# Constant bf16 products on TensorE at stage openings, ahead of the first routed blocks and behind the last

### What does this kernel compute?

```python
x = x + attn_a16(_layernorm(x))       # L0a: 32 heads of 16, 8 key heads, RoPE, causal
x = x + lora_ffn(_layernorm(x))       # L0f: x @ W_up.T + rank-8 delta of the top-1 of 4 experts
x = x + one_head(_layernorm(x))       # L0b: one head of 128, no mask
x = x + lora_ffn(_layernorm(x))       # L0g
x = x + attn_a128(_layernorm(x))      # L1a: 32 heads of 128, 8 key heads, RoPE, causal
x = x + routed_ffn(_layernorm(x))     # L1f: 4 of 16 experts per token, and a shared expert
x = x + attn_a16(_layernorm(x))       # L1b
x = x + routed_ffn(_layernorm(x))     # L1g, the last one
return x

def _layernorm(x, axis=-1, eps=1e-05):
    m = jnp.mean(x, axis=axis, keepdims=True)
    v = jnp.var(x, axis=axis, keepdims=True)
    return (x - m) / jnp.sqrt(v + eps)
```

### What was edited?

A helper issues n bf16 products of the identity with 512 columns of a constant tile, into a PSUM bank whose content is not needed at that point; no one waits for them and nothing reads them. It is called in six functions: ahead of each row's transposes in the 16-wide attention (4); at the opening (14), ahead of the second row (5) and of the first large product (9) in the dense feed-forward; at the opening (12) and ahead of each row (2) in the single head; at the opening (12) and ahead of each row (5) in the 128-wide attention; at the opening (30 in L1f, 12 in L1g), ahead of each row (4), ahead of each of the first three blocks (12) and, in L1f alone, behind the last block (120) in the routed feed-forward. The wait for a block's gathered tokens moves behind the wait for its bank, with the 12 products between the two.

```diff
--- before.py
+++ after.py
@@ -177,6 +177,12 @@
     for k in range(KC):
         mm = pe.transpose(g.bank(4 + t % 2)[:, k * P:(k + 1) * P], n.xn[:, t % n.depth, k * P:(k + 1) * P], g.ident[:, :])
     mm.then_inc(n.turned, 1)
+
+
+def keep_busy(pe, g, bank, n):
+
+    for _ in range(n):
+        pe.matmul(g.bank(bank), g.ident_b[:, :], g.ones[:, :].bitcast(BF16)[:, 0:HALF], start=True, stop=True)
 
 
 def turned_row(g, t):
@@ -615,6 +621,7 @@
                     mm.then_inc(a.stackT_ready, 1)
 
                 def turn_row(t):
+                    keep_busy(pe, g, 6, 4)
                     if t >= 2:
                         pe.wait_ge(a.xT_ready, t - 1)
                     ln_turn(pe, g, ln, t)
@@ -950,10 +957,13 @@
 
             @block.tensor
             def _(pe):
+                keep_busy(pe, g, 3, 14)
                 ln_turn(pe, g, ln, 0)
                 pe.wait_ge(loaded, 48)
                 for t in range(NT + 2):
                     if t + 1 < NT:
+                        if t == 0:
+                            keep_busy(pe, g, 3, 5)
                         ln_turn(pe, g, ln, t + 1)
                     if t < NT:
                         pe.wait_ge(xT_ready, t + 1)
@@ -966,6 +976,8 @@
                         if t >= 3:
                             pe.wait_ge(added, t - 2)
                         tile = slice(t * P, (t + 1) * P)
+                        if t == 0:
+                            keep_busy(pe, g, 3, 9)
                         pe.wait_ge(w_split, 1)
                         pe.wait_ge(x_split, t + 1)
                         for k in range(KC):
@@ -1096,7 +1108,9 @@
 
             @block.tensor
             def _(pe):
+                keep_busy(pe, g, 7, 12)
                 for t in range(NT):
+                    keep_busy(pe, g, 7, 2)
                     if t >= 2:
                         pe.wait_ge(xT_ready, t - 1)
                     ln_turn(pe, g, ln, t)
@@ -1540,10 +1554,12 @@
                     else:
                         pe.wait_ge(lin_ready, LIN[held])
 
+                keep_busy(pe, g, 0, 12)
                 for s in PE_STEPS:
                     if s[0] in PRODUCTS:
                         bank_free(s)
                     if s[0] == "x":
+                        keep_busy(pe, g, 0, 5)
                         if s[1] >= 2:
                             pe.wait_ge(x_split, s[1] - 1)
                         ln_turn(pe, g, ln, s[1])
@@ -1924,7 +1940,9 @@
 
             @block.tensor
             def _(pe):
+                keep_busy(pe, g, 0, 12 if out is not None else 30)
                 for t in range(NT):
+                    keep_busy(pe, g, 0, 4)
                     if t >= 2:
                         pe.wait_ge(x_split, t - 1)
                     ln_turn(pe, g, ln, t)
@@ -2001,11 +2019,13 @@
                     shared_down(t)
 
                 def turn_block(b):
-                    pe.wait_ge(xb_loaded[b % XRING], 16 * (b // XRING + 1))
                     if b >= 2:
                         pe.wait_ge(b_split, b - 1)
                     else:
                         pe.wait_ge(added, NT)
+                    if b < XRING:
+                        keep_busy(pe, g, 4 + b % 2, 12)
+                    pe.wait_ge(xb_loaded[b % XRING], 16 * (b // XRING + 1))
                     for k in range(KC):
                         mm = pe.transpose(g.bank(4 + b % 2)[:, k * P:(k + 1) * P], xb[:, b % XRING, k * P:(k + 1) * P],
                                           g.ident[:, :])
@@ -2057,6 +2077,8 @@
                         down(b - 1)
                     if b < NB:
                         turn_z(b)
+                if out is None:
+                    keep_busy(pe, g, 0, 120)
 
             @block.vector
             def _(dve):
```

### What does the profiler show before the change?

The page is one execution under the profiler, slowest core; times in us unless marked ns, Lnnn a source line. Parts: engine busy times, 40 slices in busy tenths (PEclk is TensorE's granted clock), DMA queues, the critical chain, the costliest instruction groups (busy, mean ns, idle before and its releaser), DMA issues. The chain is left out here.

```text
span 2717.3 us, 42184 instructions
## 1 busy us (share of the span) xinstructions
PE 2524.1 (93%) x14582; PEld 1765.4 (65%) x14582; DVE 1908.8 (70%) x3384; ACT 1498.0 (55%) x2530; POOL 875.7 (32%) x816
## 2 busy tenths in 40 slices
PE   7899989879999999999999998899868999898996
PEld 5445446758888888888888875566545444455664
DVE  6888634558777867777777778677677887376775
ACT  4777832325555555555555542566547778335663
POOL 2100114245434343434344320355411001114553
PEclk9899989889999999999999998999988999999998
DMA  4000000010000000100000003988820000149888
GB/s 178 1 1 1 1 21 1 1 51 16 24 16 24 24 20 21 28 16 24 16 24 20 17 1 141 333 214 203 186 101 1 1 1 2 64 178 300 199 196 217
DMA packets 68719, 196.24 MB, mean 72 GB/s; under 512 B 8960, under 2 KB 9728, under 8 KB 63392
## 3 DMA queue, kind: packets, MB, share of 16 engines
q1 hardware_dynamic: 47456, 144.25, 15.6%
q0 software_dynamic: 21056, 49.30, 9.6%
HBM read 153.14 MB, written 40.37 MB: 71 GB/s over the span
## 5 line engine op out<-in xcount | busy, mean ns | idle before, releaser
L1489 ACT ACTIVATE L1a_ph<-single 128x512 fp32r<-128x512 f32 (+3 forms) x384 | 174.4, 490 | 180.9 <-PE single L1574 180.2
L1480 ACT ACTIVATE L1a_probs<-pair,L1a_least 128x128 f32<-128x128 f32 (+7 forms) x256 | 190.1, 745 | 73.3 <-DVE L1a_least L1623 72.2
L1629 DVE TENSOR_TENSOR L1a_pl<-single,L1a_ph 128x512 fp32r<-128x512 f32 (+3 forms) x384 | 199.5, 549 | 42.9 <-ACT L1a_ph L1489 42.3
L1645 DVE SCALAR_TENSOR_TENSOR x<-single,L1a_rinv,x 128x512 f32<-128x512 f32 x256 | 189.4, 745 | 56.9 <-PE single L1230 56.6
L1457 POOL TENSOR_TENSOR L1a_swapped<-L1a_swapped,L1a_sin 128x512 f32<-128x512 f32 x80 | 129.2, 1615 | 301.0 <-ACT L1a_swapped L1521 301.0
L1623 DVE TENSOR_REDUCE L1a_least<-pair 128x1 f32<-128x128 f32 (+7 forms) x256 | 190.6, 750 | 42.7 <-PE pair L1563 42.1
L825 DVE TENSOR_REDUCE L0a_least<-single 128x1 f32<-128x512 f32 (+3 forms) x304 | 186.4, 657 | 37.3 <-PE single L647 19.7
L825 DVE TENSOR_REDUCE L1b_least<-single 128x1 f32<-128x512 f32 (+3 forms) x304 | 186.2, 657 | 37.2 <-PE single L647 18.1
L528 ACT ACTIVATE L0a_probsT<-pair 128x896 f32<-128x896 f32 (+2 forms) x192 | 149.0, 811 | 59.3 <-PE pair L667 47.2
L528 ACT ACTIVATE L1b_probsT<-pair 128x896 f32<-128x896 f32 (+2 forms) x192 | 149.0, 811 | 58.4 <-PE pair L667 46.2
L1574 PE MATMUL single<-ident,L1a_probs 128*128 128x128 f32 x1152 | 169.0, 274 | 0.4 <-ACT L1a_probs L1480 0.4
(11 more groups left out here) (537 smaller groups left out, 7015.6 us busy)
## 6 DMA issues: line engine op xcount, KB each, us to landing
L1f_wd<-in_L1f_w SPq DMA_DIRECT2D x48, 512.0 KB, 4.4
L1g_wd<-in_L1f_w SPq DMA_DIRECT2D x48, 512.0 KB, 4.4
L1a_raw<-in_L1a_w SPq DMA_DIRECT2D x80, 256.0 KB, 2.6
L1f_store<-in_L1f_w SPq DMA_DIRECT2D x16, 1024.0 KB, 8.1
L1g_store<-in_L1f_w SPq DMA_DIRECT2D x16, 1024.0 KB, 8.9
sum<-L0a_pad_row SPq DMA_DIRECT2D x2, 2304.0 KB, 17.0
sum<-x SPq DMA_DIRECT2D x16, 256.0 KB, 3.5
x<-sum SPq DMA_DIRECT2D x16, 256.0 KB, 6.4
```

What stands on the lines that cost most here:

```text
L1480: act.activation(probs[:, u % 2, 0:n], g.pair[u % 2][:, 0:n], ACT.Exp, bias=least[:, u % 4:u % 4 + 1], scale=-1.0, accum_out=rsum[:, h % 2 ...
L1489: act.activation(p_tile(ph, u, i), turned_bank(u, i), ACT.Copy).then_inc(p_high, 1)
L1629: dve.tensor_tensor(p_tile(pl, u, i), turned_bank(u, i), p_tile(ph, u, i).bitcast(F32), ALU.subtract)\
L1645: dve.scalar_tensor_tensor(out=g.x[:, t, :], in0=aux_bank(("O", h, t)), scalar=rinv[:, h % 2, t:t + 1], in1=g.x[:, t, :], op0=ALU.mult, op ...
```

### What were the times without the change?

| what | value |
|---|---|
| time, median of 3 runs | 2720.3 us (2717.51 to 2721.16) |
| the profiled execution: time | 2719.03 us |
| the profiled execution: span | 2717.3 us |
| mean granted TensorE clock | 0.966 |
| TensorE (PE) busy | 2524.1 us, 93%, 14582 matmuls |
| VectorE (DVE) busy | 1908.8 us, 70% |
| ScalarE (ACT) busy | 1498.0 us, 55% |
| GpSimd (POOL) busy | 875.7 us, 32% |
| DMA | 196.24 MB, mean 72 GB/s |

### What was expected?

About 66 us of busy TensorE time at half clock could give at most 33 us, only part of it setting the time. With 16 us saved and 14 us added, it predicted 2718 us, range 2706 to 2730.

### Did it help?

The kernel now needs 0.98% more time.

The changed kernel takes 2745.72 us, median of 4 runs (2737.06 to 2749.75), against 2718.96 us of the kernel before in the same comparison (2717.51 to 2721.16). The ratio is 1.0098, 95% interval 1.0084 to 1.0112: 26.8 us slower. Its profiled execution is the longest of the four (2749.75 us, span 2748.0), so the two traces stand 30.7 us apart, 4 us more than the medians.

The account below looks back on a forecast made before the run.

Parts of the forecast that it names:

- The 14 us that the prediction added up: Whole kernel: cost of new products ahead of 16-wide rows, behind the last block, in other stages' rows and at first blocks.
- The products ahead of the 16-wide rows: Both 16-wide attentions: four products ahead of seven rows delay TensorE 3 to 4 us each, perhaps half taken up later.
- The first blocks: Routed stages: products ahead of the first blocks cost 3 to 4 us; the clock saves 2 us in each stage.
- 16 us saved by the clock: Dense stages 3 us each, single head with 128-wide 2, routed first blocks 2 each, routed rows 2, 1991 to 1995 us 2.
- The openings fall into idle time and cost nothing: Stage openings: most of some 500 products, about 0.22 us each at full clock, were said to fall into idle time.
- The slower ending that the prediction named: Products ahead of rows run at half clock (0.43 us each), given back nowhere: 2732 us; chance of any slower result 0.28.
- The 120 products end their stage 2 us late and save 2 us: Behind the last block: 26 us from 1962 us, ending some 2 us after VectorE; 2 us saved at 1991 to 1995 us.

### Why was the prediction wrong?

Forecast were 2718 us and a range of 2706 to 2730, from 2720; measured were 2745.7 us against 2719.0. The main cause: products were put into loops whose pace TensorE's own progress sets, and nothing further on took the delay up. The four ahead of each row of the two 16-wide attentions cost 12.9 us when added alone and gave back 13.5 us when removed alone. The twelve ahead of each of the first three routed blocks gave back 9.9 us when removed alone, cost 5.2 us (ratio 1.0010, 0.9998 to 1.0021) when added alone, and 23.1 us when 24 stood there. Everything else without the 120 behind the last block is 2 us over before. That makes 20 to 25 of the 26.8 us. Another 1 to 2 us are read in traces for the 120; no run has them alone. (L0a and L1b are the two 16-wide attentions, L0f and L0g the dense stages, L0b the single head, L1a the 128-wide attention, L1f and L1g the routed stages.) What is left is within the scatter of the runs: the kernel before alone ran from 2708.9 to 2727.3 us across the comparisons.

The 14 us that the prediction added up is also the low end of its own terms (6 to 8, 2, 3, 3 to 4); with their middles it would have come out at the time of the kernel before, still 26 us short of what was measured.

- **The products ahead of the 16-wide rows: 3 to 4 us per stage, half taken up later. Wrong, and the largest miss.** The row loop of the first such stage, L0a, ran 4.9 us longer (its last projection started at 31.66 instead of 26.47 us, in a stage that began 0.3 us later): 7.1 us of filling, two of the seven fours at or near half clock (1.71 and 1.08 us instead of 0.86), less 2 us that the loop took up. And nothing was taken up later: L0a was 4.7 us longer, the second 16-wide stage 6.3. TensorE does idle later in L0a, 8.8 us between 80 and 120 us, but it waits there for VectorE and ScalarE, whose own work had been released 5 us late. After the change it idles 8.9 us in the same window; its longest wait, 2.65 us until 90.59 us, came back as 2.45 us until 95.78. The forecast took idle time further down a chain for slack.
- **The first blocks: 3 to 4 us cost, 4 us gained, a sum near zero. Wrong.** TensorE's waits for gathered tokens looked like room. Each gather beyond the third waits in the code until an earlier block has been transposed, and each load of down weights for an earlier block's last product. So products ahead of a block hold back the very transfers that TensorE waits for next. The gathers were issued 7.8 and 9.9 us late where the stage had begun 5.3 us late, and the waits grew from 24.1 to 29.3 us. In the first such stage the third block's transposes came 6.4 us later within the stage, for 7.8 us of products. That these two orders in the code are the path was read from the traces and the code, not tested by changing the ring.
- **16 us saved by the clock. Wrong in size: about 4 us are seen.** The clock did stay up in most of the places named: the mean grant rose from 0.966 to 0.983. The dense stages L0f and L0g became 1.7 and 2.4 us shorter (3 each had been forecast); in L0f TensorE had worked at half clock without idle time from 400 us, and now does so at 1.00. Even that may be only in part the products' doing: in one trace with new products in the 16-wide attentions alone, L0f was 1.5 us and L0g 0.9 us shorter than before. In the rows of the first routed stage the clock was gained and spent on the filling: from the first transpose to the first gate product it took 9.4 us before at half clock (1637.47 to 1646.87), and 9.5 us after at full clock with the products between them (1642.90 to 1652.36).
- **The openings fall into idle time and cost nothing. Right in one stage of six.** In L1f thirty products, and four of the first row, ended as that row came. In the others TensorE could start only behind the barrier, 2.0 to 2.5 us ahead of the first row, and the products needed more even at full clock. The first row came later behind the norm's start by 2.4 us in L0f (2.3 to 4.7), 2.6 in L0b, 0.7 in L0g, 1.7 in L1a and 2.6 in L1g (2.5 to 5.1). In L0f, L0b and L1g the clock fell as the products ran, and they took 4.87 us (14), 4.77 us (14) and 5.30 us (16). All openings and the other rows together still cost only 2.0 us (ratio 0.9997 to 1.0029).
- **The slower ending that the prediction named: products ahead of the rows at half clock, given back nowhere, 2732 us.** The kernel with the 16-wide row products alone took 2734.0 us. "Given back nowhere" held. Half clock was the smaller part: four of its fourteen fours behind the first rows held their row back by 1.70 us instead of 0.86, 3.4 us in sum; in the whole change it was about 1.9 us.
- **The 120 products end their stage 2 us late and save 2 us.** Right in the first half: 1.3 us by the trace of the whole change, 1.8 us by that without the 16-wide row products. Wrong in the second: the clock had fallen again when the rows of L1b came.

The Trainium skill, page "TensorE: Matmul & The Clock Gate", section "What's actually happening", says of modelling that the ramp penalty is under 1% of a typical kernel's span. This kernel's clock falls many times, and and the 95 us for which TensorE was busy at half clock before (estimated from windows of 2 us) bound the penalty at 48 us, 1.8%; what the runs show is less, 4 us in the two dense stages, 0.15% of 2719 us.

### What carries over to other kernels?

A product that keeps the clock up is free only while TensorE waits for something that no product of its own releases: a barrier, a first load, a norm. Count that wait from the moment TensorE gets past the barrier, not from its last product, and at the half-clock price (0.43 us here): five openings of six were too long. In a loop where TensorE sets the pace, or where its progress releases the transfers it waits for, each product costs up to its full price (0.217 us here), and idle time further down is no slack if the engines there are fed by the same chain. Judge such a change by the spans of the stages, not by the granted clock, which rose here while the kernel slowed.

### What did the runs show of the hardware that had not been expected?

- **The grant can fall just as filling products start.** In the single head TensorE idled from 445.2 us. The slice from 447 to 448 us has 0.65, so 0.7 us of it at half clock: the grant fell at about 447.3, and the first product began at 447.46. In the last stage it fell at about 2386.1, with the first product at 2385.91. The 2.1 us wait ahead of the last shared products in L1g left them at full clock before (eight took 3.70 us) and at half after (5.40 us), with the same wait. Whether a short wait costs the clock changes with when it falls. The opening of L0f shows the same: its fourteen products took 4.87 us in the kernel after and 2.97 us, at full clock, in the kernel without the 16-wide row products.
- **The profile's clock reads 1.00 at the start of the program, and the products show otherwise.** The first four new products, at 9.90 us, take 1.87 us (about 0.43 us each, after the latency of one) in a stretch printed as 1.00; from 21.73 us four take 1.03 us. The price of products tells the clock where the column does not.
- **Transposes alone can bring the clock up.** In the single head of before, TensorE had nothing but the rows' transposes from 446.2 to 452.1 us, and the slices go from 0.50 (446 to 448 us) to 0.70 (448 to 450 us) to 1.00. The Trainium skill, page "TensorE: Matmul & The Clock Gate", section "Part 4: PE-mode transpose", says that the full clock does not engage for transpose mode. This trace differs, and the measurement decides; in L1f of before, with waits of 0.36 to 0.56 us between the rows, the transposes did run at half clock for 9 us.
